# Splitting the first norms of batches 1 to 3 between VectorE, ScalarE and GpSimd in a transformer-block kernel

### Which function is being tuned?

```python
# step 1 (_L0_cond_ref): norm of x + proj, with gamma and beta, added to x
z   = x + proj
x   = x + (z - mean(z)) / sqrt(var(z) + 1e-6) * gamma + beta
# step 2 (_L1_cond_ref): 16 heads of 128, MLP of 2048
x1  = (x - mean(x)) * rsqrt(var(x) + 1e-6) * (1 + scale1) + shift1
q, k, v = split(x1 @ qkv_w + qkv_b)
p   = softmax(q @ k.T * 128**-0.5)
x   = x + gate1 * ((p @ v) @ out_w + out_b)
x2  = norm(x) * (1 + scale2) + shift2
x   = x + gate2 * (gelu(x2 @ ffn_w1 + ffn_b1) @ ffn_w2 + ffn_b2)
```

### Which lines change?

For batches 1 to 3, z stays in `raw`, and VectorE only takes the two sets of moments. ScalarE computes z * rstd + shift, with shift = -mean * rstd from GpSimd, then GpSimd multiplies by gamma and adds to x; ScalarE then makes the normed x of step 2 in the same way. Batch 0 stays as it was. The places in the lists: for batch 1 the first scaling stands behind tile S 3 of head 0, the moments of x behind S 3 of head 1 and Q of head 2, the second scaling behind S 3 of head 2. For batches 2 and 3 (the last heads before them are 7 and 11) the first scaling stands behind O of head 2 or 6, the second behind the second V tile. VectorE's turns of head 1 partly, and those of heads 7 and 11 wholly, stand later. GpSimd does its eight passes at the end of heads 0, 6 and 10, and the low parts in heads 7 and 11 stand behind the divisions.

```diff
-    put(DVE_EXTRA, _next[0], ("inv", _n, 3), ("turn", _n, 0))
-    put(DVE_EXTRA, clump_tiles(_n)[1][2] if _n in (7, 11) else _next[1],
-        ("turn", _n, 1), ("turn", _n, 2), ("turn", _n, 3))
+    _late = ("V", 0, 0, 3) if _n == 1 else clump_tiles(_n)[1][2] if _n in (7, 11) else _next[1]
+    put(DVE_EXTRA, _next[0], ("inv", _n, 3))
+    put(DVE_EXTRA, _late if _n in (7, 11) else _next[0], ("turn", _n, 0))
+    put(DVE_EXTRA, _late, ("turn", _n, 1), ("turn", _n, 2), ("turn", _n, 3))
...
-def put_stage0(b, sums, affs, hats):
+def put_norm(b, sums, scaled, moments, hats):
     for _i in range(TT):
         put(DVE_EXTRA, sums[_i], ("sum", b, _i))
-        put(DVE_EXTRA, affs[_i], ("aff", b, _i), ("mom", b, _i))
-        put(DVE_EXTRA, hats[_i], ("hat0", b, _i))
-put_stage0(1, [("V", 0, 0, 1)] * 4, [("V", 0, 0, 2)] * 2 + [("V", 0, 0, 3)] * 2, [("S", 2, 3)] * 4)
+        put(ACT_EXTRA, scaled, ("scaled", b, _i))
+        put(DVE_EXTRA, moments[_i], ("mom", b, _i))
+        put(ACT_EXTRA, hats, ("hat0", b, _i))
+put_norm(1, [("V", 0, 0, 1)] * 4, ("S", 0, 3), [("S", 1, 3)] * 2 + [("Q", 2)] * 2, ("S", 2, 3))
 for _b in (2, 3):
     _n = HG * _b
-    put_stage0(_b, [("O", _n - 8)] * 2 + [("O", _n - 7)] * 2, [("O", _n - 6), ("O", _n - 5)] + [("S", _n - 1, 3)] * 2,
-               [_v[1]] * TT)
+    put_norm(_b, [("O", _n - 8)] * 2 + [("O", _n - 7)] * 2, ("O", _n - 6), [("S", _n - 1, 3)] * 2 + [_v[0]] * 2, _v[1])
...
+            def inverse_std_and_shift(call):
+                inverse_std(call)
+                shifts[0] += 1
+                nc.gpsimd.tensor_scalar(shift[:, :], mean_var[:, :, 0], -1.0, 1.0, ALU.mult, ALU.mult).then_inc(mean_neg, 1)
+                pool.wait_ge(mean_neg, shifts[0])
+                pool.wait_ge(rstd_ready, call + 1)
+                nc.gpsimd.tensor_tensor(shift[:, :], shift[:, :], rstd[:, :], ALU.mult).then_inc(shift_ready, 1)
+            def gamma_and_x(b):
+                for i in range(TT):
+                    pool.wait_ge(z_scaled, TT * (b - 1) + i + 1)
+                    nc.gpsimd.tensor_tensor(raw[:, i, :], raw[:, i, :], wide[:, 0, :], ALU.mult).then_inc(z_gamma, 1)
+                for i in range(TT):
+                    at = TT * b + i
+                    pool.wait_ge(z_gamma, TT * (b - 1) + i + 1)
+                    pool.wait_ge(xb_done, at + 1)
+                    nc.gpsimd.tensor_tensor(acc[:, at, :], acc[:, at, :], raw[:, i, :], ALU.add).then_inc(x_added, 1)
...
                 if n == 0:
-                    inverse_std(2)
+                    inverse_std_and_shift(2)
+                if n in (7, 11):
+                    inverse_std_and_shift(2 * (b + 1) + 1)
...
-                    if n >= LAG - 1:
+                    if n >= LAG - 1 and n not in (7, 11):
                         low_part(n - LAG + 1, t)
...
+                if n in (7, 11):
+                    for t in range(TT):
+                        low_part(n - LAG + 1, t)
+                if n == 0:
+                    gamma_and_x(1)
                 if n == 1:
-                    inverse_std(3)
+                    inverse_std_and_shift(3)
...
                 if n in (5, 9):
-                    inverse_std(2 * (b + 1))
+                    inverse_std_and_shift(2 * (b + 1))
                     add_beta(b + 1, range(2, 4))
-                if n in (7, 11):
-                    inverse_std(2 * (b + 1) + 1)
+                if n in (6, 10):
+                    gamma_and_x(b + 1)
...
+                elif kind == "scaled":
+                    b, i = n, tile[2]
+                    if i == 0:
+                        act.wait_ge(shift_ready, 2 * b - 1)
+                    nc.scalar.activation(raw[:, i, :], raw[:, i, :], ACT.Identity, bias=shift[:, i:i + 1],
+                                         scale=rstd[:, i:i + 1]).then_inc(z_scaled, 1)
+                elif kind == "hat0":
+                    b, i = n, tile[2]
+                    if i == 0:
+                        act.wait_ge(shift_ready, 2 * b)
+                    nc.scalar.activation(raw[:, i, :], acc[:, TT * b + i, :], ACT.Identity, bias=shift[:, i:i + 1],
+                                         scale=rstd[:, i:i + 1]).then_inc(hat_done, 1)
...
                 elif kind == "mom":
+                    if b:
+                        dve.wait_ge(x_added, TT * (b - 1) + i + 1)
                     moments(a, i)
```

More of the change, by code:

```diff
@@ L140 @@
     put(DVE_EXTRA, ("S", _n, 3), ("inv", _n, 1), ("inv", _n, 2))
-    put(DVE_EXTRA, _next[0], ("inv", _n, 3), ("turn", _n, 0))
-    put(DVE_EXTRA, clump_tiles(_n)[1][2] if _n in (7, 11) else _next[1],
-        ("turn", _n, 1), ("turn", _n, 2), ("turn", _n, 3))
-def put_stage0(b, sums, affs, hats):
+    _late = ("V", 0, 0, 3) if _n == 1 else clump_tiles(_n)[1][2] if _n in (7, 11) else _next[1]
[3 more added lines that the diff above has]
+def put_norm(b, sums, scaled, moments, hats):
     for _i in range(TT):
         put(DVE_EXTRA, sums[_i], ("sum", b, _i))
-        put(DVE_EXTRA, affs[_i], ("aff", b, _i), ("mom", b, _i))
-        put(DVE_EXTRA, hats[_i], ("hat0", b, _i))
-put_stage0(1, [("V", 0, 0, 1)] * 4, [("V", 0, 0, 2)] * 2 + [("V", 0, 0, 3)] * 2, [("S", 2, 3)] * 4)
+        put(ACT_EXTRA, scaled, ("scaled", b, _i))
+        put(DVE_EXTRA, moments[_i], ("mom", b, _i))
+        put(ACT_EXTRA, hats, ("hat0", b, _i))
+put_norm(1, [("V", 0, 0, 1)] * 4, ("S", 0, 3), [("S", 1, 3)] * 2 + [("Q", 2)] * 2, ("S", 2, 3))
 for _b in (2, 3):
     _n = HG * _b
-    _y, _v = clump_tiles(_n - 1)
-    put_stage0(_b, [("O", _n - 8)] * 2 + [("O", _n - 7)] * 2, [("O", _n - 6), ("O", _n - 5)] + [("S", _n - 1, 3)] * 2,
-               [_v[1]] * TT)
+    _v = clump_tiles(_n - 1)[1]
+    put_norm(_b, [("O", _n - 8)] * 2 + [("O", _n - 7)] * 2, ("O", _n - 6), [("S", _n - 1, 3)] * 2 + [_v[0]] * 2, _v[1])
 RES_AT = [clump_tiles(NH - 9)[0], clump_tiles(NH - 5)[0], [("Z", 0, i) for i in range(TT)],
@@ L242, in hid @@
             return hid0 if u == 0 else (probT[:, 0:2], V)[u % 2]
+        shift = sb("shift", [P, TT])
         ps_s = ctx.enter_context(nc.psum_tensor("ps_s", [P, 4, 512], F32))
@@ L314, in build @@
         x_new = sem("x_new")
+        mean_neg = sem("mean_neg")
+        shift_ready = sem("shift_ready")
+        z_scaled = sem("z_scaled")
+        z_gamma = sem("z_gamma")
+        x_added = sem("x_added")
         x_stored = sem("x_stored")
@@ L470, in keep_x @@
             def keep_x(b):
-                sp.wait_ge(x_new, b + 1)
+                if b:
+                    sp.wait_ge(x_added, TT * b)
+                else:
+                    sp.wait_ge(x_new, 1)
                 sp.dma_start(rows(x_mid, b), acc[:, tiles(b), :]).then_inc(x_stored, 16)
@@ L659, in inverse_std @@
                 nc.gpsimd.tensor_tensor(rstd[:, :], rstd[:, :], minus_half[:, :], ALU.pow).then_inc(rstd_ready, 1)
+            shifts = [0]
+            def inverse_std_and_shift(call):
[14 more added lines that the diff above has]
+                    nc.gpsimd.tensor_tensor(acc[:, at, :], acc[:, at, :], raw[:, i, :], ALU.add).then_inc(x_added, 1)
             def add_proj(b):
```

### Where does the old version spend its time?

How to read it: one execution, slowest core, us unless ns; L and a number is a source line. 1 busy time by engine, 2 the same in 40 slices (tenths; PEclk the granted TensorE clock), 3 DMA queues, 4 the chain that set the end, 5 groups by cost and what they waited for, 6 DMA issues and landing times.

```text
span 1536.1 us, 17897 instructions
## 1 busy us (share of the span) xinstructions
PE 1474.4 (96%) x6414; PEld 1189.9 (77%) x6414; DVE 895.2 (58%) x1573; ACT 566.7 (37%) x1166; POOL 775.3 (50%) x803
## 2 busy tenths in 40 slices
PE   4798999999999999999999999999999899999998
PEld 2286777778888888888888888888887788888886
DVE  5668869654564745546455464678666634333356
ACT  1035445454353533536344362533643221111110
POOL 2846848277573638739255783754765305122000
PEclk9899999999999999999999999999999899999999
DMA  9456866775754655756374484847576475333343
GB/s 323 141 146 188 256 162 168 206 233 178 205 165 137 193 159 169 233 164 207 98 219 155 153 266 138 240 131 212 156 251 175 164 249 204 110 107 112 110 131 103
DMA packets 217992, 273.31 MB, mean 178 GB/s; under 512 B 12320, under 2 KB 143456, under 8 KB 214824
## 3 DMA queue, kind: packets, MB, share of 16 engines
q1 hardware_dynamic: 181040, 205.05, 45.0%
q10 hardware_dynamic: 36864, 67.13, 13.4%
HBM read 175.60 MB, written 96.53 MB: 177 GB/s over the span
## 4 chain that ended last, share of the span: by engine, by line
PE 80%; DVE 10%; ACT 3%; DMA 2%; POOL 2%; ACTq 1%; issue 1%; SPq 1%; DVEq 0%; POOLq 0%
PE ps_m L1169 59%; PE ps_s L1169 19%; ACT prob L853 2%; DVE stats L943 1%; DVE prob L1058 1%; DVE acc L970 1%; DVE raw L891 1%; ACTq L810 1%; DMA probT<-p_mid 1%; DVE raw L967 1%; PE ps_m L1177 1%; POOL probT L708 1%; DVE QK L1007 1%; DMA p_mid<-prob 1%; DMA raw<-x_mid 1%
## 5 line engine op out<-in xcount | busy, mean ns | idle before, releaser
L708 POOL TENSOR_TENSOR probT<-probT 128x512 fp32r<-128x512 f32 x256 | 326.7, 1312 | 320.9 <-ACT probT L862 320.2
L1169 PE MATMUL ps_m<-xT,W 128*128 128x512 f32 x1536 | 360.1, 390 | 0.3 <-DVE xT L1005 0.3
L1169 PEld LDWEIGHTS ps_m<-xT,W 128*128 128x128 f32 x1536 | 288.6, 188 | 61.3 <-DVE xT L1005 1.4
L702 POOL TENSOR_SCALAR prob<-prob,row_inv 128x512 f32<-128x512 f32 x256 | 175.7, 708 | 58.6 <-DVE row_inv L1053 58.0
L853 ACT ACTIVATE prob<-ps_s,neg_max 128x512 f32<-128x512 f32 x256 | 172.8, 689 | 81.9 <-DVE neg_max L1048 58.9
L1169 PE MATMUL ps_s<-QK 128*128 128x512 f32 x768 | 188.2, 393 | 6.9 <-DVE QK L1007 6.9
L1169 PE MATMUL ps_m<-probT,V 128*128 128x512 f32 x768 | 185.3, 390 | 0.7 <-POOL probT L708 0.7
L1169 PE MATMUL ps_m<-W,O 128*128 128x512 f32 x768 | 179.7, 393 | 5.0 <-DVE V L1005 5.0
L802 ACT ACTIVATE QK<-ps_m,cols 128x512 fp32r<-128x512 f32 x128 | 87.6, 695 | 258.3 <-PE ps_m L1169 258.1
L1007 DVE SCALAR_TENSOR_TENSOR QK<-ps_m,cols,QK 128x512 fp32r<-128x512 f32 x128 | 95.5, 746 | 146.2 <-ACT QK L802 146.1
L1169 PE MATMUL ps_m<-W,xT 128*128 128x512 f32 x768 | 177.1, 389 | 0.0
(11 more groups left out here) (135 smaller groups left out, 1337.9 us busy)
## 6 DMA issues: line engine op xcount, KB each, us to landing
p_mid<-prob SPq DMA_DIRECT2D x256, 256.0 KB, 5.5
probT<-p_mid ACTq DMA_DIRECT2D x256, 256.0 KB, 4.3
xT<-xT_mid SPq DMA_DIRECT2D x96, 512.0 KB, 6.5
xT_mid<-xT SPq DMA_DIRECT2D x8, 2048.0 KB, 7.5
raw<-in_L_cond_qkv_w SPq DMA_DIRECT2D x12, 1024.0 KB, 6.3
raw<-in_L_cond_ffn_w SPq DMA_DIRECT2D x8, 1024.0 KB, 9.0
acc<-in_x SPq DMA_DIRECT2D x4, 1024.0 KB, 8.2
ada_raw<-in_L_cond_ada_w SPq DMA_DIRECT2D x4, 1024.0 KB, 11.3
```

Of the source, the lines that this page charges most:

```text
L702: nc.gpsimd.tensor_scalar(prob_tile(n, t), prob_tile(n, t), row_inv[:, t:t + 1], 1.0, ALU.mult, ALU.mult).then_inc(norm_done, 1)
L708: nc.gpsimd.tensor_tensor(low, f(low), f(probT[:, HI, j, :]), ALU.subtract).then_inc(c_lo, 1)
L1169: last = mm(out_ap, stationary(a, k), moving(c, k), start=(k == 0 and n == 0), stop=(k == last_k - 1 and n == len(PAIRS) - 1))
```

### What were the times without the change?

| what | value |
|---|---|
| median of 3 runs | 1535.91 us (1533.69 to 1536.06) |
| the profiled execution, its own time | 1537.82 us |
| its span in the profile | 1536.1 us |
| TensorE busy | 1474.4 us, 96% of the span |
| VectorE busy | 895.2 us, 58% |
| ScalarE busy | 566.7 us, 37% |
| GpSimd busy | 775.3 us, 50% |
| granted TensorE clock, mean | 0.987 |
| ScalarE ACTIVATE, 128x512, mean of one (exponentials, L853) | 689 ns |
| chain that ended last | PE 80%, DVE 10%, ACT 3% |

### Faster or slower?

Run time stayed within half a per cent, down by 0.37%.

| what | before | after |
|---|---|---|
| median of 6 runs each | 1535.04 us | 1529.07 us (1528.13 to 1530.27) |
| ratio | 1 | 0.9963 (0.9952 to 0.9975) |
| the profiled execution, its own time | 1537.82 us | 1528.56 us |
| its span | 1536.1 us | 1526.8 us |
| VectorE busy | 895.2 us | 865.7 us |

The change takes 6.0 us off. The two intervals overlap, so the size is about 4 to 6 us. A ratio here is not the quotient of the two medians and can differ a little from it.

The account below looks back on a forecast made before the run. TensorE, busy for 96% of the span, was taken to bound the kernel. Gains of 0.5, 1 and 3.2 us for batches 1, 2 and 3, about 4.7 us off, gave 1531.2 us, range 1525 to 1537.

Parts of the forecast that it names:

- batch 3: Heads 8 to 11: no hold by load issues; keeps about 1 us of waits, gains 2 us idleness, up to 1.6 us clock; 3.2 us.
- Batch 1: Heads 1 to 4: GpSimd's passes and ScalarE's scalings delay S tiles and X tiles; little gain, 0.5 us in the sum.
- Batch 2: Heads 5 to 7: scalings behind held load issues push exponentials by 2.4 us, cancelling the removed 2.41 us wait; net 1 us.
- small waits ahead of score tiles: TensorE's small waits before S tiles, about 4 us, counted among some 19 us within reach.
- The rival: VectorE, awaiting GpSimd's sums, holds K and V low parts 3 us per batch; 1540 us; slower by over 0.2%: 0.11.

### Why was the prediction right, and where its terms were off?

The prediction was 1531.2 us, 4.7 us off; measured were 1529.07 us, 6.0 us off, and 3.9 us off in a second series with more runs.

The main cause is batch 3, as predicted. In the kernel before, VectorE's passes for that norm stood ahead of its maxima for heads 10 and 11 and, with the moments for 5.6 us, ahead of the low part of the first V tile. So TensorE waited 0.8 us at head 11 and 2.61 us ahead of the output products, and then ran 24 products in 7.37 us instead of 5.6. With the norm of batch 3 alone divided over the three engines the kernel took 1531.42 us where the one before took 1535.01 (ratio 0.9981, 0.9971 to 0.9991); the whole change took 1531.01 us beside 1534.95 (ratio 0.9978). The stretch of heads 8 to 11, from the K tile of head 8 to that of head 12, fell to 67.9 us from 71.6, 71.8 and 73.1 us in three profiles with the old norm and order of that batch. The prediction gave this batch 3.2 us: 2 us of idleness and up to 1.6 of clock, with 1 us of waits kept. Against the mean of the three it was 4.3 us, since only 0.3 us of waits was kept.

The placement of other work alone does not give this gain. With the new order and all norms left on VectorE, heads 8 to 11 took 71.7 us: the wait moved from the output products to the second X tile (1.68 us), and twelve products behind it took 4.60 us instead of 3.0. Whether the division would give it in the old order is open, as that was not tried. In time the two are not told apart: the new order alone took 1532.13 us, ratio 0.9990 (0.9976 to 1.0004), and its trace gains elsewhere, in heads 5 to 7.

Batch 1 was predicted at about 0.5 us, because ScalarE's scalings delay head 1's parts and then stand ahead of the X tiles. The mechanism is there: new waits of 1.2 and 0.6 us at head 1, where head 2 began 2.4 us later counted from head 1, and a wait of 2.4 us in place of 4.8 ahead of X. Heads 1 to 4 took 50.8 us in place of 51.4 to 52.6; the upper end of that gain is not the change's own, since the granted clock around X was 0.58 or 0.60 in two of the four profiles with the old norm and 0.79 in the other two. With batch 1 alone divided, head 5 began 1.8 us earlier than in the kernel before and head 4's stored probabilities were there 1.9 us earlier; but ScalarE took 3.83 us in place of 2.98 to issue their loads, TensorE waited 2.91 us in place of 1.90 at head 7, and ten products behind that took 4.15 us in place of 2.60. The kernel took 1534.99 us against 1535.01: at the end, nothing.

Batch 2 was predicted to gain 1 us, on the ground that ScalarE's scalings behind the held load issues cost 2.4 us and cancel the 2.41 us wait that goes. This is the step that failed, in two terms. The scalings took 2.9 us (four at the 0.69 us that the prediction itself gives are 2.8), and the waits ahead of head 7's scores grew from 2.5 to 5.5 us in all. And the clock behind them was left out: from the first of the twelve score products to the next tile it took 5.23 us in place of 3.75, a wait of 0.58 included in the latter, and the granted clock of those 6 us was 0.59 where it had been 1.00. Part of that is no effect of the change: in the three kernels that kept this batch's norm on VectorE beside some other part of the change, TensorE waited 2.3 to 2.9 us and 0.58 us there, and the clock was lowered as well, to 0.72. Heads 5 to 7, from the K tile of head 5 to that of head 8, took 64.8 us, as against 63.8 to 64.9 with the old norm and order, so the gain was none. Moved ahead of the load issues, the same scalings left a wait of 3.4 us in all, the stretch took 61.8 us, and the kernel 1529.29 us against 1531.01 (the intervals touch). The new order by itself brought that stretch to 62.4 us. What dividing batch 2 lost therefore lies mostly in where ScalarE's passes stood, by one profile of each kernel; that batch with the new order and its norm on VectorE, beside a divided batch 3, was not tried.

So the sum came out close in part by luck: batch 3 gave more than it was given, and batches 1 and 2 less. The small waits ahead of score tiles, put at about 4 us, add up to 5.4 us in the kernel before; no term of the sum rests on them. The rival, VectorE waiting in order for GpSimd's sums, did not cost much: in the change it waited 2.6 us in six pieces in all three batches, and 2.4 us for GpSimd's divisions.

### What carries over to other kernels?

When passes are moved from a busy engine to one with spare time, look for what that engine's queue is held by at the very place: here a wait for stored data and four load issues on ScalarE turned 2.9 us of cheap work into as much waiting of TensorE. Price a wait of TensorE with and without the slow clock behind it, since of waits of about 2 us here some were followed by it and some were not. And ask of each relieved wait what the engine meets next: batch 1's lead of 1.8 us had shrunk to 1.0 us once ScalarE had issued the next loads, and the kernel's time showed none of it. A clock that differs between profiles of the same stretch, as at batch 1's X tiles, is not to be counted for a change on one profile.

### What did the runs show of the hardware?

VectorE's pass with two inputs from SBUF took 0.73 to 0.75 us alone and 1.65 to 1.81 us beside GpSimd's two-input passes, which themselves grew from 1.26 to 1.37 and up to 1.49 us each; with GpSimd's low parts moved away, the same passes were back at 0.73 to 0.75 us. The Trainium skill, "SBUF — State Buffer", section "Who interferes with whom", says that a VectorE instruction with two SBUF inputs contends with a GpSimd instruction that reads SBUF; the traces agree. The change has none of these VectorE passes left in batches 1 to 3, and its GpSimd passes took 1.28 to 1.33 us each.

In the 6 us behind the one wait of 5.5 us TensorE's granted clock was 0.59 in both profiles of the change, and it stayed at 1.00 behind the waits of 1.90 and 0.58 us that stood there before. Behind first waits of 2.31, 2.42 and 2.91 us at the same place, in three other kernels, it was 0.72, and ten products took 3.97 to 4.15 us in place of 2.60. Ahead of the output products such waits were not always followed by the lower clock: behind 2.24 and 2.61 us 24 products took 7.36 and 7.37 us, behind 1.94 us and, in batch 2 of the kernel before, 2.41 us they took 5.74:

```profile
269.18 7.36 PE L1249 MATMUL ps_m<-W,O 128*128 128x512 f32 x24 [2.24 <-DVE V L1085]
```

```profile
269.95 5.74 PE L1249 MATMUL ps_m<-W,O 128*128 128x512 f32 x24 [1.94 <-DVE V L1085]
```

The first is the kernel with batch 1 alone divided, the second that with batch 2 alone.

ScalarE took 2.56 to 3.83 us in eight profiles to issue the same four loads at that place, 3.29 and 2.56 us in the two of the change itself, with its compute behind them in its order.

A ScalarE pass from SBUF to SBUF with scale and bias by row took 810 ns by the profile, 0.71 us from start to start, more than VectorE's 589 ns for the same work.
